# Expert weights split by halves in evenly spaced slots, in a fused attention and expert kernel

## What was changed

- The 22 matrices after the first two no longer go by iterations. Matrix m has a first slot, (m - 2) * 11 // 2, counted over the 128 slots of the stage, so that they follow each other at 5 or 6 slots.
- Each matrix is treated as two halves with a transfer, a high part and a low part each. ScalarE makes the high part of half h at slot first + h, VectorE the low part at slot first + 2 + h, and SyncE issues the transfer of half h of matrix m + 2 (the same staging buffer) at slot first + 5 + h of its own program.
- w1 is now treated as w2: ScalarE makes the high part in one pass that also multiplies by 64, and VectorE makes the low part. GpSimd has no part in the weights.
- SyncE's other transfers are now placed at slots too; the store of the parts of item i + 2 comes before the load of the negated maxima of item i.

```diff
@@ -239,8 +239,7 @@
         mask_ready, seen_ready = sem("mask_ready"), sem("seen_ready")
         prefixed, ohp_ready, pos_ready = sem("prefixed"), sem("ohp_ready"), sem("pos_ready")
         dispatched = [sem("dispatched_even"), sem("dispatched_odd")]
-        w_loaded = [sem("w1_loaded"), sem("w2_loaded")]
-        wscaled = sem("wscaled")
+        w_loaded = [[sem(f"w{k + 1}_loaded{h}") for h in range(2)] for k in range(2)]
         whi_ready = [sem("w1hi_ready"), sem("w2hi_ready")]
         wlo_ready = [sem("w1lo_ready"), sem("w2lo_ready")]
 
@@ -282,25 +281,22 @@
 
 
 
+
         FIRST_MATS = 2
 
-        def mats(i):
-            if i < 0:
-                return range(0, FIRST_MATS)
-            more = 2 * E - FIRST_MATS
-            return range(FIRST_MATS + more * i // B, FIRST_MATS + more * (i + 1) // B) if i < B else range(0)
-
-        def weight_views(m):
+        def first_slot(m):
+            return (m - FIRST_MATS) * 11 // 2
+
+        def mats_at(i, s, late):
+
+            return [m for m in range(FIRST_MATS, 2 * E) if first_slot(m) + late == 8 * i + s]
+
+        def weight_views(m, h):
             e, k = divmod(m, 2)
             if k == 0:
-                t = w1s[:, e].rearrange("p h c i -> p h (c i)")
-                return t[:, 0], t[:, 1], wstage[:, 0]
-            return w2s[:, e, :, 0, :], w2s[:, e, :, 1, :], wstage[:, 1].rearrange("p (c d) -> p c d", c=IC)
-
-        def halves(m):
-            if m % 2 == 0:
-                return [slice(0, I), slice(I, 2 * I)]
-            return [slice(0, IC // 2 + 1), slice(IC // 2 + 1, IC)]
+                return w1s[:, e, 0, h], w1s[:, e, 1, h], wstage[:, 0, h * I:(h + 1) * I]
+            part = slice(0, IC // 2 + 1) if h == 0 else slice(IC // 2 + 1, IC)
+            return w2s[:, e, part, 0, :], w2s[:, e, part, 1, :], wstage[:, 1].rearrange("p (c d) -> p c d", c=IC)[:, part]
 
 
         STEPS = ["inval_first", "own_first", "idx_first", "rows", "l_sub", "top_sub", "tops",
@@ -368,11 +364,15 @@
                 sp.dma_start(qop[64:65, b % 2, g].rearrange("o j (c q) -> o (j c) q", c=2),
                              negmT[0:8, g, :]).then_inc(negm_loaded[g], 16)
 
-            def weights(m):
+            def weights(m, h):
                 e, k = divmod(m, 2)
-                wait_some(sp, wlo_ready[k], 2 * e)
+                wait_some(sp, wlo_ready[k], 2 * (e - 1) + h + 1 if e > 0 else 0)
                 src = (w1, w2)[k][e].rearrange("(c p) i -> p c i", p=128)
-                sp.dma_start(wstage[:, k, :].rearrange("p (c i) -> p c i", c=(KC, IC)[k]), src).then_inc(w_loaded[k], 16)
+                if k == 0:
+                    src = src[:, h]
+                else:
+                    src = src[:, 0:IC // 2 + 1] if h == 0 else src[:, IC // 2 + 1:IC]
+                sp.dma_start(weight_views(m, h)[2], src).then_inc(w_loaded[k][h], 16)
 
             load_x(0)
             sp.dma_start(klen_i[:], klen.partition_broadcast(128)).then_inc(klen_loaded, 16)
@@ -384,8 +384,9 @@
             store_parts(0)
             load_qk(0, 0)
             load_qk(0, 1)
-            weights(0)
-            weights(1)
+            for m in range(FIRST_MATS):
+                for h in range(2):
+                    weights(m, h)
             store_parts(1)
             load_qk(1, 0)
             load_qk(1, 1)
@@ -393,23 +394,28 @@
             load_x(2)
             load_negm(0, 0)
             store_parts(2)
-            for m in mats(0):
-                weights(m)
+            for m in range(FIRST_MATS, FIRST_MATS + 2):
+                for h in range(2):
+                    weights(m, h)
 
             for i in range(B):
-                if i >= 1 and has(i + 1):
-                    load_qk(i + 1, 1)
-                load_negm(i, 1)
-                if i >= 1 and has(i + 2):
-                    store_parts(i + 2)
-                if has(i + 2):
-                    load_qk(i + 2, 0)
-                if has(i + 4):
-                    load_ctx(i + 4)
-                if has(i + 1):
-                    load_negm(i + 1, 0)
-                for m in mats(i + 1):
-                    weights(m)
+                for s in range(HEADS):
+                    if s == 0 and i >= 1 and has(i + 1):
+                        load_qk(i + 1, 1)
+                    if s == 1 and i >= 1 and has(i + 2):
+                        store_parts(i + 2)
+                    if s == 2:
+                        load_negm(i, 1)
+                    if s == 4 and has(i + 2):
+                        load_qk(i + 2, 0)
+                    if s == 5 and has(i + 4):
+                        load_ctx(i + 4)
+                    if s == 6 and has(i + 1):
+                        load_negm(i + 1, 0)
+                    for h in range(2):
+                        for m in mats_at(i, s, 5 + h):
+                            if m + 2 < 2 * E:
+                                weights(m + 2, h)
                 if i == 2:
                     sp.dma_start(b1s[0:E * IC], b1.rearrange("e (c i) -> (e c) i", i=128)).then_inc(b1_loaded, 16)
                     sp.dma_start(pred[:, 0:1], bp1.rearrange("(p o) -> p o", o=1)).then_inc(pred_loaded, 16)
@@ -473,13 +479,6 @@
                 pool.wait_ge(ve2_ready, b + 1)
                 g.tensor_tensor(rs2[:, par:par + 1], vpe[:], neghalf[:], ALU.pow).then_inc(rs2_ready, 1)
 
-            def weight_low(m):
-                e = m // 2
-                hi, lo, src = weight_views(m)
-                pool.wait_ge(whi_ready[0], e + 1)
-                for part in halves(m):
-                    g.tensor_tensor(lo[:, part], src[:, part], hi[:, part], ALU.subtract).then_inc(wlo_ready[0], 1)
-
             def low(b):
                 pool.wait_ge(hi_ready, b + 1)
                 g.tensor_tensor(parts[:, 1:4:2, :], qkf[:, b % RING], parts[:, 0:3:2, :], ALU.subtract).then_inc(lo_ready, 1)
@@ -513,9 +512,6 @@
             g.iota(seen[:, 0, :], pattern=[[CAP // S, E]], base=0, channel_multiplier=0,
                    allow_small_or_imprecise_dtypes=True).then_inc(pool_const, 1)
             low(2)
-            for m in mats(-1):
-                if m % 2 == 0:
-                    weight_low(m)
             g.memset(sum_w[:], 1.0).then_inc(pool_const, 1)
             g.memset(mean_col[:], 1.0 / S).then_inc(pool_const, 1)
             g.iota(choice_off[:], pattern=[[B * S, TOPK]], base=-int(FAR), channel_multiplier=0,
@@ -536,20 +532,17 @@
                    allow_small_or_imprecise_dtypes=True).then_inc(pool_const, 1)
 
             for i in range(B + LAST):
-                if has(i - 2):
-                    rstd(i - 2)
-                if i == 2:
-                    group_rstd(2)
-                if has(i - 3):
-                    dispatch(i - 3)
-                if has(i - 2):
-                    low_rows(i - 2)
-                if has(i + LEAD):
-                    low(i + LEAD)
-                for m in mats(i):
-                    if m % 2 == 0:
-                        weight_low(m)
-
+                for s in range(HEADS):
+                    if s == 0 and has(i - 2):
+                        rstd(i - 2)
+                    if s == 0 and i == 2:
+                        group_rstd(2)
+                    if s == 1 and has(i - 3):
+                        dispatch(i - 3)
+                    if s == 3 and has(i - 2):
+                        low_rows(i - 2)
+                    if s == 4 and has(i + LEAD):
+                        low(i + LEAD)
 
             pool.wait_ge(av_ready, 2 * B)
             g.memset(xg_pay.rearrange("p r f -> p (r f)"), -1.0).then_inc(xg_set, 1)
@@ -646,23 +639,11 @@
                 wait_some(act, dispatched[par], 48 * (b // 2))
                 a.activation(xrow[:, par, 0:D], xn2[:], ACT.Copy).then_inc(hi2_ready, 1)
 
-            def weight_scale(m):
-                e = m // 2
-                act.wait_ge(w_loaded[0], 16 * (e + 1))
-                a.activation(wstage[:, 0], wstage[:, 0], ACT.Copy, scale=WS).then_inc(wscaled, 1)
-
-            def weight_high(m):
+            def weight_high(m, h):
                 e, k = divmod(m, 2)
-                hi, _, src = weight_views(m)
-                if k == 0:
-                    act.wait_ge(wscaled, e + 1)
-                    a.activation(hi, src, ACT.Copy).then_inc(whi_ready[0], 1)
-                else:
-                    act.wait_ge(w_loaded[1], 16 * (e + 1))
-                    a.activation(hi, src, ACT.Copy, scale=WS).then_inc(whi_ready[1], 1)
-
-            def weight_ops(i):
-                return [(op, m) for m in mats(i) for op in ((weight_scale, weight_high) if m % 2 == 0 else (weight_high,))]
+                hi, _, src = weight_views(m, h)
+                act.wait_ge(w_loaded[k][h], 16 * (e + 1))
+                a.activation(hi, src, ACT.Copy, scale=WS).then_inc(whi_ready[k], 1)
 
             normal_q(0)
             high(0)
@@ -672,14 +653,13 @@
             copy_v(0)
             normal_q(2)
             high(2)
```

(38 more changed lines are left out.)

## The computation

```python
# x and ctx_2048: (16, 128, 256), float32; 8 heads, head size 16; 12 experts, top 3, H = 256, I = 640
def _L0_xcond_ref(q, k, v, k_length):            # q = layernorm(x), k = v = ctx_2048
    ...
    s = SCALE * jnp.log(k_length.astype(jnp.float32))[:, None, None, None]
    attn = jnp.einsum('bhdq,bhdk->bhqk', qh, kh)
    attn = jax.nn.softmax(s * attn, axis=-1)
    out = jnp.einsum('bhqk,bhdk->bhdq', attn, vh)
    return out.reshape(b, hd, lq)
...
        logits = jnp.einsum('bsh,he->bse', x, Wr) + br
        probs = jax.nn.softmax(logits, axis=-1)
        top_vals, top_idx = jax.lax.top_k(probs, K)
        ew = jax.nn.softmax(top_vals, axis=-1)
        out = jnp.zeros_like(x)
        for e in range(E):
            sel = top_idx == e
            mask = sel.any(axis=-1)
            cnt = sel.sum()
            w_e = jnp.sum(jnp.where(sel, ew, 0.0)) / jnp.maximum(cnt, 1).astype(ew.dtype)
            h = jax.nn.relu(jnp.einsum('bsh,hi->bsi', x, w1[e]) + b1[e])
            h = jnp.einsum('bsi,ih->bsh', h, w2[e]) + b2[e]
            out = out + mask[..., None].astype(x.dtype) * (w_e * h)
        pooled = out.mean(axis=1)
        phi = jax.nn.sigmoid(jax.nn.relu(pooled @ Wp1 + bp1) @ Wp2 + bp2)
        phi_mask = (phi > 0.7).astype(out.dtype)[:, :, None]
        return out * (1.0 - phi_mask * 0.8)
...
    x = x + _L0_xcond_ref(_layernorm(x, axis=-1), ctx_2048, ctx_2048, itok_B_779_1933)
    x = x + _L0_ffn_ref(_layernorm(x, axis=-1), ...)
    return x
```

## Where the time went without the edit

| | |
|---|---|
| median of 3 runs | 580.56 us (579.33 to 584.83) |
| the profiled execution's own time | 584.0 us |
| its span in the profile | 582.2 us |
| mean granted TensorE clock | 0.800 |
| attention stage in the trace | about 39 us to 302 us |
| expert stage | about 315 us to 525 us |

### Its profile

One profiled execution on the slowest core, in us unless ns is written; L12 is line 12 of the kernel. 1 busy time (PEld: TensorE's weight loads), 2 busy tenths in 40 slices (PEclk: granted clock), 3 DMA queues, 4 the chain that ended last, 5 costly groups with the idle time before them and its releaser, 6 DMA issues.

```text
span 582.2 us, 11887 instructions
## 1 busy us (share of the span) xinstructions
PE 472.6 (81%) x3611; PEld 302.3 (52%) x3611; DVE 331.2 (57%) x875; ACT 284.8 (49%) x580; POOL 270.0 (46%) x312
## 2 busy tenths in 40 slices
PE   0359879959969979889544999999999999998085
PEld 0013323323333333333223899999999998776084
DVE  4456475736666675765458855555555555444164
ACT  3346646556654665664611654444555555554011
POOL 4313434354453463643567656555666666412011
PEclk9999755575585595965855999999999999999555
DMA  4753624544534655543342222222222211000772
GB/s 128 210 186 108 193 82 141 158 137 146 180 115 137 189 157 155 169 107 111 111 160 71 64 70 70 78 75 75 67 68 75 69 59 48 25 15 3 243 236 99
DMA packets 62486, 66.78 MB, mean 115 GB/s; under 512 B 7701, under 2 KB 54613, under 8 KB 62299
## 3 DMA queue, kind: packets, MB, share of 16 engines
q1 hardware_dynamic: 51291, 43.78, 25.3%
q0 software_dynamic: 7968, 19.09, 10.4%
q10 hardware_dynamic: 3168, 3.15, 1.7%
HBM read 44.22 MB, written 24.61 MB: 118 GB/s over the span
## 4 chain that ended last, share of the span: by engine, by line
PE 65%; DMA 13%; DVE 9%; issue 4%; ACT 4%; SPq 3%; POOL 2%; DVEq 0%; ACTq 0%; POOLq 0%
PE bank L1307 18%; PE bank L1322 17%; PE bank L1160 7%; PE bank L1171 7%; PE bank L1148 6%; DMA wstage<-L_ffn_w 5%; DMA qk_parts<-parts 3%; PE bank L1356 2%; PE bank L1295 2%; PE bank L1179 2%; DMA w1s<-y_rows 1%; DVE w2s L790 1%; DVE negm L782 1%; PE bank L1186 1%; ACT prob L630 1%
## 5 line engine op out<-in xcount | busy, mean ns | idle before, releaser
L782 DVE TENSOR_REDUCE negm<-bank 128x2 f16<-128x512 f32 x128 | 87.3, 686 | 70.0 <-PE bank L1148 69.6
L732 ACT ACTIVATE wstage<-bank,b1T 128x256 f32<-128x256 f32 (+1 forms) x180 | 73.4, 431 | 103.4 <-PE bank L1307 100.3
L1307 PE MATMUL bank<-qkop,w1s 128*128 128x256 f16 (+1 forms) x1080 | 109.9, 257 | 0.6 <-DVE qkop L1029 0.5
L630 ACT ACTIVATE prob<-bank 128x512 f32<-128x512 f32 x128 | 75.8, 593 | 70.2 <-PE bank L1160 69.5
L1322 PE MATMUL bank<-w2s,mixed 128*128 (+1 forms) x885 | 103.9, 272 | 3.2 <-issue 3.1
L569 POOL DMA_INDIRECT y_rows<-prob,dest x59 | 62.2, 1055 | 82.8 <-DVE prob L1090 61.5
L1307 PEld LDWEIGHTS bank<-qkop,w1s 128*128 (+1 forms) x1080 | 92.9, 99 | 11.3 <-DVE qkop L1029 0.8
L1322 PEld LDWEIGHTS bank<-w2s,mixed 128*128 128x128 f16 x885 | 85.0, 98 | 16.3 <-issue 5.7
L1078 DVE TENSOR_TENSOR mixed<-wstage,mixed 128x768 f16<-128x768 f32 (+1 forms) x72 | 50.6, 705 | 69.4 <-ACT mixed L739 69.4
L1160 PE MATMUL bank<-qkop 128*128 128x256 f16 x256 | 69.0, 367 | 20.0 <-ACT prob L630 12.8
L1148 PE MATMUL bank<-qkop 64*128 64x256 f16 x256 | 69.1, 367 | 19.0 <-DMA qkop<-qk_parts 17.8
(11 more groups left out here) (164 smaller groups left out, 518.1 us busy)
## 6 DMA issues: line engine op xcount, KB each, us to landing
wstage<-L_ffn_w SPq DMA_DIRECT2D x24, 640.0 KB, 4.6
qkop<-qk_parts SPq DMA_DIRECT2D x64, 128.0 KB, 3.0
qk_parts<-parts SPq DMA_DIRECT2D x16, 256.0 KB
qk_parts<-parts SPq DMA_DIRECT2D x32, 128.0 KB
mixed<-ctx SPq DMA_DIRECT2D x16, 128.0 KB, 2.6
out<-prob SPq DMA_DIRECT2D x8, 256.0 KB, 2.2
qkop<-L_ffn_b SPq DMA_DIRECT2D x1, 1536.0 KB, 7.7
x_all<-x SPq DMA_DIRECT2D x1, 1280.0 KB, 7.3
```

What stands on the lines that cost most here:

```text
L630: a.activation(prob[:, g, j], sk[s % 2][:].rearrange("p (c q) -> p c q", c=KC), ACT.Exp).then_inc(prob_ready, 1)
L732: a.activation(hid[:, c, 0:w], bank[c][:, 0:w], ACT.Relu, bias=b1T[:, bass.ds(e, 1), c] if n >= STATIC else b1T[:, e, c:c + 1], scale=1.0 ...
L782: v.tensor_reduce(negm[:, g, j], sq[s % 2][:].rearrange("p (c k) -> p c k", c=2), AX.X, ALU.max, negate=True).then_inc(max_ready, 1)
L1307: mm = t.matmul(bank[c][:, 0:w], lhs, xT[:, par, xp * KC + k, 0:w], start=(i == 0), stop=(i == len(terms) - 1))
```

## A guess before measuring

The prediction took TensorE, at half or full clock, to set the attention stage's pace. Savings of 25 us over 12 iterations, 4 us at the last stall and 2 us from first transfers gave 580.6 - 31 = 550 us, 8 in 10 between 528 and 576.

## Timing with the edit

Run time went down by 6.7%.

The changed kernel takes 543.26 us (median of 4 runs, 539.38 to 547.54) against 579.94 us before; the ratio is 0.933, with a 95% interval of 0.924 to 0.943. The profiled execution took 545.4 us and its span is 543.7 us.

A forecast was written before the change was run, and what follows sets the result against it.

The forecast's parts named there:

- stalls end the spells at full clock: Attention stage: a full-clock spell of TensorE ends in a stall, as from 216 to 220 us, then the clock is 0.50.
- only a part of the gain at full clock would come: Attention stage, 12 iterations: about half to two thirds of the gain comes, 25 us, against about 43 us at full clock throughout.
- an early stall by the query and key loads: Early attention stage: some stall from these loads still costs a part of the gain, leaving 25 us.
- The ends of the stage: Start and end of the attention stage: 2 us from smaller first transfers, 4 us from the last stall before the expert stage.
- the smaller first transfers: Start of the kernel: smaller first transfers give 2 us.
- the last stall before the expert stage: End of the attention stage: TensorE's stand from 284 to 288 us goes, giving 4 us.
- the stalls came mostly by ScalarE, standing before a late transfer: Attention stage: ScalarE waits for late weight transfers, 18.6 us in 7 waits for w2 alone, and holds back the exponentials.
- The stores moved ahead: Attention stage: the change moves the stores of the parts forward, listed among its remedies for stalls; no separate size given.
- VectorE as the new limit at full clock: Attention stage: VectorE's added 1.3 us an iteration is harmless at half clock, near the limit at full, 12.5 to 13 us.
- The size of the added work: VectorE gains about 20 us over 16 iterations, 1.3 us each.
- The rival, VectorE's work making it slower: Attention stage: full-clock spells disappear, VectorE delays maxima over 0.7 us an iteration, about 590 us; slower by over 1%: 0.10.

## Review

### Why the prediction was right, and where a term was off

The main cause of the 37 us is the new schedule of the weights and of SyncE's transfers, and not the cheaper treatment of w1. With the slots, the halves and the new order of the transfers, but w1 treated as before, the kernel took 554.63 us, a ratio of 0.952 where the whole change has 0.933. With the new treatment of w1 alone the ratio was 1.003. In the kernel before, ScalarE stood 27.2 us before transfers of weights and VectorE 27.3 us before high parts of w2; in the changed kernel these waits are 0.8 and 0 us.

In the attention stage, from the first exponential to the last, TensorE's idle time went from 37.1 to 19.5 us, and the busy time of the same 1250 matmuls from 218.4 to 197.9 us: 17.6 + 20.5 = 38.1 us. The mean granted clock was 0.74 instead of 0.68. By length times 2 x (1 - mean clock), an estimate, TensorE spent about 164 us at half clock before and about 113 us in the changed kernel. How much of the 20.5 us is the clock alone is not shown: in a second profile of the changed kernel the mean clock was 0.77 and the busy time 198.2 us.

**That stalls end the spells at full clock was right for the long ones.** The trace of before shows the clock at 1.00 until TensorE stands still from 123.28 to 129.65 us, and 0.50 behind it; the same with the stalls that begin at 169.5, 216.5 and 246.7 us. The changed kernel has a fall at 142 us too, where TensorE's longest gap in the 6 us before was 0.75 us, so not every spell ended in a stall of microseconds. The Trainium skill, TensorE: Matmul & The Clock Gate, section HAM oscillation, says that waits for DMA between bursts of matmuls throw the engine back to half clock; the trace agrees with that where TensorE waited 2.89 us for a transfer of the negated maxima, up to 95.45 us, and the clock fell from 1.00 to 0.50.

**That only a part of the gain at full clock would come was right, and its size too, though not for the reason given.** The forecast was 12.5 to 13 us for an iteration of the attention pipeline at full clock, 16.2 us at half, and 25 us saved over the 12 iterations from the second to the fourteenth turned attention. By the additions of the attention to `x_all`, one an iteration, these twelve took 274.81 - 78.62 = 196.2 us before and 243.04 - 71.78 = 171.3 us after, 24.9 us less. Single iterations of the changed kernel took 12.2 to 13.6 us in spells at full clock and 15.8 to 16.2 us at half. I had held an early stall by the query and key loads responsible for the part that does not come; TensorE waits for them only 0.7 us. What holds it back is that the clock stays low for long. The windows of the changed kernel (length, busy us and instructions of PE, PEld, DVE, ACT and POOL, then clock, DMA share, GB/s):

```profile
96.00:100.00 4.00, 4.00 (x26) 1.20 (x25) 1.48 (x4) 2.25 (x5) 1.15 (x1) 0.50 0.33 96
...
124.00:128.00 4.00, 4.00 (x19) 2.48 (x18) 2.27 (x4) 3.09 (x8) 3.38 (x4) 0.50 0.59 188
...
132.00:136.00 4.00, 3.68 (x33) 1.48 (x36) 3.43 (x10) 3.15 (x6) 0.76 (x2) 1.00 0.43 143
```

After the wait of 2.89 us that ends at 95.45 us TensorE is busy without a gap and stays at 0.50 up to about 131 us: behind a gap of 3 us came 36 us at the slow pace. A second stretch at 0.50, from 142 to 176 us, came with no gap over 0.75 us.

**The ends of the stage were mis-sized.** The forecast, 580.6 - 31 = 550 us, gave 2 us to the smaller first transfers and 4 us to the last stall before the expert stage. Up to the second attention added, the changed kernel is 78.62 - 71.78 = 6.8 us ahead, and the last two iterations went from 296.0 - 274.8 = 21.2 to 256.8 - 243.0 = 13.7 us, 7.5 us less; the changed kernel has no weights left there, the kernel before still has two matrices in its last iteration of exponentials. That is 14.3 us instead of 6, 8.3 us more, and it accounts for the difference between the 550 us of the forecast and the 543 us measured. The early part doesn't come from the first transfers: the first exponential begins at 34.4 us before and 34.8 us after. A stall of TensorE of 4.26 us, up to 76.64 us, is a part of it.

**That the stalls came mostly by ScalarE, standing before a late transfer, missed.** Between 36 and 290 us of the kernel before, three long gaps of TensorE, 4.26, 6.37 and 3.92 us, 14.6 in all, came by VectorE, which stood in its own order before a high part of w2 that ScalarE makes two slots later. ScalarE did not stand before the transfer of w2 in these three. The gaps over 0.9 us that came by ScalarE's outputs are 1.64, 2.92, 1.04, 3.06, 2.29 and 1.31 us, 12.3 in all. The last stall before the expert stage, for which the forecast counted 4 us, is the one of 3.92 us.

Taking VectorE's stalls away was no gain by itself either. With only these low parts moved to slots 6 and 7 of the kernel before, it took 580.36 us, ratio 0.992. TensorE's idle time in the stage fell from 37.1 to 20.1 us, but the busy time of its matmuls rose from 218.4 to 231.3 us, and ScalarE still stood 19.1 + 10.9 = 30.0 us before the transfers. A stall that goes is time saved only where TensorE doesn't run slower for it.

**The stores moved ahead were a gain, as forecast, but only with the rest.** With this order undone in the changed kernel it took 556.99 us, about 12 us more than the 544.88 us of the changed kernel measured again; done alone in the kernel before, ratio 0.995.

**VectorE as the new limit at full clock was right.** The forecast called its added work harmless at half clock and near the limit at full. The chain of waits of the changed kernel in a spell at full clock runs nearly through VectorE alone:

```profile
204.94 0.84 DVE w2s L769
...
207.23 0.69 DVE w2s L769
207.92 0.61 DVE negm L762
...
213.66 1.61 DVE seen L817
215.26 0.73 DVE w1s L769
216.00 0.60 DVE negm L762
```

Two of its spells at full clock ended in waits of TensorE for VectorE's addition of the attention, 2.01 us up to 191.51 us and 1.81 us up to 217.07 us. The size of the added work was too high: the forecast gave VectorE about 20 us more, and it has 13.0 us more. Its low parts of w1 take 20.9 us, but those of w2 fell from 24.6 to 19.4 us. GpSimd lost 30.6 us of the 35.4 forecast.

The rival, VectorE's work making it slower (590 us), didn't come: with w1 back on two passes of ScalarE and on GpSimd, but in the slots, the kernel took 554.63 us, 10 us more than the 544.88 us of the changed one. That work was dearer there, 1.40 us a half on GpSimd and one more pass of 0.73 us on ScalarE, against a mean of 0.87 us on VectorE.

**The parts do not add up.** Undone one at a time in the changed kernel, and measured against its 544.88 us, late transfers cost 13 us, the order of the stores 12 us, the treatment of w1 10 us, and whole matrices 6 us, together 41 us of 37. Done one at a time in the kernel before, the treatment of w1, the order of the stores and VectorE's order gave +0.3%, -0.5% and -0.8% of its time, and the last two together -0.6%. In these four kernels ScalarE stood 27.4 to 33.3 us before the transfers, at least as long as the 27.2 us before. What was saved elsewhere did not reach the end of the stage.

With the transfers issued five slots later but the slots kept, ScalarE's waits were back at 18.9 us, and that cost only 13 us. TensorE was idle for 17.8 us there, not longer than in the changed kernel, and by the estimate above it spent about 114 us at half clock, as in the changed kernel (113); the ten us more of the stage lie in the stretches at full clock. So the wait before the transfers is one part of the cause and not the whole. Neither the early transfers alone nor the even spacing alone was tried on the kernel before, and the rest of the division stays open.

### What to carry to other kernels

When one engine stands in program order before a transfer, give that transfer its lead first and then judge the rest: here a pass of ScalarE less, a better order on VectorE and earlier stores were each worth under 1% before, and the pass and the stores about 2% each once the transfers were early. The schedule that won spreads the side work evenly over the slots of the pipeline, in smaller pieces, with each engine's piece at a later slot than the one it waits for; which of these three counts most is not shown. Where TensorE sets the pace, look at both its idle time and the busy time of the same matmuls: a stall that goes can come back as slower matmuls.

### What the runs showed of the hardware

The clock's way back was slower than I had thought. In the changed kernel TensorE, busy 4.00 of 4.00 us in the windows from 96 to 128 us, was granted 0.50 all along and 1.00 only from about 131 us. The kernel before has stretches at 0.50 of 51, 38, 31, 14 and 27 us; the first has another gap of 4.26 us in it, the second the end of the gap of 6.37 us, and the last one of 1.31 us. The attention stage of the changed kernel reached a mean of 0.74, while the expert stage ran at 1.00 in both kernels but for its first few us. The Trainium skill, TensorE: Matmul & The Clock Gate, section What's actually happening, ties the full clock to how busy the engine has recently been; here the profile showed TensorE as busy all through those windows at 0.50, and no run shows what brought the clock back.

A higher clock is not a shorter time. Two executions of the changed kernel had mean clocks of 0.74 and 0.77 in the attention stage, and the stage took 217.4 and 217.9 us. With the maxima ahead of the stores the mean clock was 0.77 too and the stage took 227.6 us:

```profile
34.10:261.70 227.60, 194.48 (x1250) 75.98 (x1248) 165.14 (x441) 139.52 (x303) 83.00 (x111) 0.77 0.52 157
```

TensorE was idle for 33.1 us in it (227.6 - 194.5), and for 19.5 and 19.8 us in the other two.
